# Splitting the weights of a two-block graph network on ScalarE and VectorE, and the second block's first scores as x(Wa) on TensorE

## The edit

GpSimd keeps only the twelve pieces of the first weight. Of the 72 others, 40 (all of block 0's second weight and block 1's first) are split beside the counts, six per tile in six slots: the SyncE queue loads and stores them, ScalarE takes the high half in one instruction, and VectorE the low half one tile later, in one instruction. None is left in the eight heads. The 32 pieces of block 1's second weight are split in pairs in block 1, from its opening on.

The scores of block 1 no longer come from h. During the second layer's linear product VectorE forms the sums W a (48 row sums of 128 x 512), split into halves as `v1`. Eighteen small matmuls per tile of x (four columns each) give the four scores of a pair of heads: `pair_scores(0, ..)` behind each turned output tile, `pair_scores(1, ..)` behind each tile of head 0's features. Two rows of scores are stored together. VectorE's row sums on block 1's features are gone; its row maxima of head 0 start beside that head's features; and the first chunk of head 0 is multiplied tile by tile as the weights come.

```diff
-        N_EARLY = 30
-        N_LATE = len(JOBS) - N_EARLY
-        EARLY = [range(N_EARLY * t // T, N_EARLY * (t + 1) // T) for t in range(T)]
-        LATE = [range(N_EARLY + N_LATE * g // HA, N_EARLY + N_LATE * (g + 1) // HA) for g in range(HA)]
-
-        halves_early = hl_out[:, :, 0:1024].rearrange("p s (l n) -> p s l n", l=2)
-        halves_late = xt[:, :, :, :, :].rearrange("p a l k n -> p (a l k n)")[:, 0:2048].rearrange(
-            "p (s l n) -> p s l n", s=2, l=2)
-
-        def wsp(m):
-            return (halves_early if m < N_EARLY else halves_late)[:, m % 2]
+        N_A = N_W2A + HB * KF
+        SLOTS_A = 6
+        BATCH = [range(min(N_A, SLOTS_A * b), min(N_A, SLOTS_A * (b + 1))) for b in range(T)]
+        V_SLOTS = 4
+        V_STEP = [range(24 * t // T, 24 * (t + 1) // T) for t in range(T)]
+        LATE = [range(N_A + 2 * i, N_A + 2 * i + 2) for i in range(KB)]
+        LATE_AT = [LATE[i + 2] if i + 2 < KB else range(0) for i in range(KB)]
+        stage_a = hreg[:, 7 * 1024:].rearrange("p (s n) -> p s n", n=512)
+        halves_a = [hl_out[:, i, 0:1024].rearrange("p (l n) -> p l n", l=2) for i in range(2)]
+        halves_a += [zb[:, :].bitcast(F16)[:, i * 1024:(i + 1) * 1024].rearrange("p (l n) -> p l n", l=2) for i in range(2)]
+        halves_a += [nomask[:, 8 + i, 0:1024].bitcast(F16).rearrange("p (l n) -> p l n", l=2) for i in range(2)]
+        halves_b = arow1[:, :, :].rearrange("p a n -> p (a n)").bitcast(F16).rearrange("p (s l n) -> p s l n", s=2, l=2)
+        v_piece = hreg[:, 0:V_SLOTS * 512].rearrange("p (s n) -> p s n", n=512)
+        v_row = [arow1, stage]
+        def job(m):
+            rows, w, ap, to = JOBS[m]
+            if m < N_A:
+                return stage_a[0:rows, m % SLOTS_A, 0:w], halves_a[m % SLOTS_A][0:rows, :, 0:w], ap, to
+            return stage[0:rows, m % 2, 0:w], halves_b[0:rows, m % 2, :, 0:w], ap, to
...
-                nc.gpsimd.tensor_tensor(lo, stage[0:rows, n % 2, 0:w], hi, ALU.subtract).then_inc(w_lo, 1)
-                if n >= NW0:
-                    pool.wait_ge(w_lo, n + 1)
-                    pool.dma_start(to, wsp(m)[0:rows, :, 0:w]).then_inc(ws_stored[m % 2], 16)
...
+                nc.gpsimd.tensor_tensor(lo, stage[:, n % 2, 0:FH], hi, ALU.subtract).then_inc(w_lo, 1)
...
+            def load_job(m):
+
+                if m >= SLOTS_A:
+                    sp.wait_ge(job_lo, m - SLOTS_A + 1)
+                view, _, ap, _ = job(m)
+                sp.dma_start(view, ap).then_inc(job_in[m % SLOTS_A], 16)
+
+            def job_io(jobs):
+
+                for m in jobs:
+                    _, halves, _, to = job(m)
+                    sp.wait_ge(job_lo, m + 1)
+                    sp.dma_start(to, halves).then_inc(job_stored[m % SLOTS_A], 16)
+                    if m + SLOTS_A < N_A:
+                        load_job(m + SLOTS_A)
...
+            def load_v(j):
+
+                if j >= V_SLOTS:
+                    sp.wait_ge(v_sum, 2 * (j - V_SLOTS + 1))
+                if j % KF == 2 and j // KF in (1, 2):
+                    load_v_row(j // KF + 1)
+                sp.dma_start(v_piece[:, j % V_SLOTS, :], JOBS[N_W2A + j][2]).then_inc(v_in[j % V_SLOTS], 16)
+
+            for m in BATCH[0]:
+                load_job(m)
+            for b in range(T):
+                job_io(BATCH[b])
...
+            for j in range(24):
+                load_v(j)
+            sp.wait_ge(v_sum, 48)
+            for m in LATE[0]:
+                load_late(m)
...
+            def pair_scores(i, t, out):
+
+                if t == 0:
+                    pe.wait_ge(v1_ready, i + 1)
+                terms = [(j, lx, lv) for j in range(KF) for lx, lv in ((0, 0), (0, 1), (1, 0))]
+                for j, lx, lv in terms:
+                    last = nc.tensor.matmul(out, xt[:, t % 2, lx, j, :], v1[:, j, lv, i, :],
+                                            start=(j, lx, lv) == terms[0], stop=(j, lx, lv) == terms[-1])
+                last.then_inc(al1_done, 1)
...
+                    pe.wait_ge(xt_lo, 2 * T)
+                    pair_scores(0, T - 1, PS[0:P, 7, 300:304])
             def turn_y(d):
                 turn_x(T + d, ytile[0:P, d % 2, :], lambda: pe.wait_ge(y_done, d + 1))
+                if d >= 1:
+                    pair_scores(0, d - 1, PS[0:P, 7, 300:304])
...
                 head_features(0, t)
-            head_scores(0)
-            for t in range(3):
-                head_features(1, t)
+                if t == 0:
+                    pe.wait_ge(al1_used, T)
+                    turn_scores(G1, 2, 2)
+                if t >= 2:
+                    pe.wait_ge(al1_used, T + t - 1)
+                pair_scores(1, t, PS[0:P, t % 2, 0:4])
+            head_features(1, 0)
+            pe.wait_ge(al1_used, 2 * T)
             pe.wait_ge(alt_used, 2)
-            pe.wait_ge(lin_used_a, D2 + T + 2)
-            pe.wait_ge(lin_used_v, D2 + T + 2)
-            pe.wait_ge(al_sum, 2 * (D2 + 2))
-            turn_m(G1)
-            pe.wait_ge(mt_used, rows(G1))
-            for t in range(3, T + 5):
+            turn_scores(G1 + 2, 2, 2)
+            turn_m(G1, 3)
+            for t in range(1, T + 5):
                 if t < T:
                     head_features(1, t)
                 if t >= 5:
+                    if t == 5:
+                        pe.wait_ge(alt_used, 3)
+                        pe.wait_ge(mt_used, rows(G1))
                     chunk(0, -1, t - 5)
-            head_scores(1)
+                    chunk(0, 0, t - 5)
             for k in range(HB):
...
             def split_jobs(jobs):
                 for m in jobs:
-                    rows, w, _, _ = JOBS[m]
-                    if m == N_EARLY:
-                        act.wait_ge(lin_done, T)
-                    if m >= 2:
-                        act.wait_ge(ws_stored[m % 2], 16 * (m // 2))
-                    high_piece(NW0 + m, wsp(m)[0:rows, 0, 0:w], stage[0:rows, m % 2, 0:w])
+                    view, halves, _, _ = job(m)
+                    if m == N_A:
+                        act.wait_ge(v_sum, 48)
+                    halves_free(act, m)
+                    piece_in(act, m)
+                    nc.scalar.activation(halves[:, 0], view, ACT.Copy, scale=W_SCALE).then_inc(job_hi, 1)
+
+            def scores_in(i, t, src):
+
+                act.wait_ge(al1_done, i * T + t + 1)
+                nc.scalar.activation(al[0:P, :, G1 + 2 * i:G1 + 2 * i + 2, t], src.rearrange("p (a h) -> p a h", a=2),
+                                     ACT.Copy, scale=1.0 / W_SCALE).then_inc(al1_used, 1)
...
-                split_jobs(EARLY[b])
-            scores_out(HA, 0)
+                split_jobs(BATCH[b])
+            scores_out(HA, 0, 7)
...
-                if g < HA:
-                    split_jobs(LATE[g])
...
             for t in range(T):
                 head_high(0, t)
-            scores_out(1, 1)
-            for t in range(2):
-                head_high(1, t)
-            m_out(G1)
-            weights_of(G1, lambda t: head_high(1, t + 2) if t + 2 < T else None)
+                if t == 0:
+                    scores_out(2, 1, 2)
+                scores_in(1, t, PS[0:P, t % 2, 0:4])
+                if t in (3, 7):
+                    split_jobs(LATE[t // 4])
+            head_high(1, 0)
+            scores_out(2, 2, 2)
+            m_out(G1, 3)
+            weights_of(G1, lambda t: head_high(1, t + 1) if t + 1 < T else None)
...
+            def split_jobs(jobs):
+                for m in jobs:
+                    view, halves, _, _ = job(m)
+                    dve.wait_ge(job_hi, m + 1)
+                    nc.vector.scalar_tensor_tensor(out=halves[:, 1], in0=view, scalar=W_SCALE, in1=halves[:, 0],
+                                                   op0=ALU.mult, op1=ALU.subtract).then_inc(job_lo, 1)
+
+            def weight_sums(js):
+                for j in js:
+                    k, i = j // KF, j // (2 * KF)
+                    dve.wait_ge(v_row_in[k % 2], 32 * (k // 2 + 1))
+                    dve.wait_ge(v_in[j % V_SLOTS], 16 * (j // V_SLOTS + 1))
+                    for a in range(2):
+                        if j:
+                            dve.wait_ge(v_sum, 2 * j + a - 1)
+                        nc.vector.tensor_tensor_reduce(out=junk_v[:, a], in0=v_piece[:, j % V_SLOTS, :],
+                                                       in1=v_row[k % 2][:, a, :], scale=W_SCALE, scalar=0.0,
+                                                       op0=ALU.mult, op1=ALU.add,
+                                                       accum_out=v1_f[:, k, a, j % KF:j % KF + 1]).then_inc(v_sum, 1)
+                    if j % (2 * KF) == 2 * KF - 1:
+                        dve.wait_ge(v_sum, 2 * j + 2)
+                        sums_ = v1_f[:, 2 * i:2 * i + 2].rearrange("p h a k -> p k a h")
+                        high, low = [v1[:, :, l, i, :].rearrange("p k (a h) -> p k a h", a=2) for l in range(2)]
```

(156 more changed lines are left out.)

94 lines of the change are left out of this document (47 added, 47 removed).

## What the kernel has to compute

```python
h = (x @ W).reshape(N, heads, d_out)
as_n = jnp.einsum('nhd,hd->nh', h, a_src)
ad_n = jnp.einsum('nhd,hd->nh', h, a_dst)
e = leaky_relu(as_n[src] + ad_n[dst], 0.2)
e_max = segment_max(e, dst); ex = exp(e - e_max[dst])
alpha = ex / (segment_sum(ex, dst)[dst] + 1e-16)
out = segment_sum(alpha[:, :, None] * h[src], dst)   # + bias
# block: h = layer1(x, 4 heads x 512); h = elu(h); y = layer2(h, 1 head x 768)
# x = layernorm(x + y), twice: block 0, then block 1
```

## Baseline

| stretch of the profiled execution, us | stage | length | PE busy | DVE busy | ACT busy | POOL busy |
|---|---|---|---|---|---|---|
| 60 to 252 | counts, first linear layer | 192.0 | 162.85 | 147.24 | 89.79 | 71.43 |
| 345 to 750 | heads 1 to 7 | 405.0 | 229.66 | 345.23 | 184.94 | 85.98 |
| 750 to 820 | second layer's linear product | 70.0 | 61.97 | 19.21 | 6.69 | 5.14 |
| 893 to 985 | output tiles of block 0 | 92.0 | 86.51 | 52.64 | 10.71 | 5.64 |
| 1000 to 1070 | block 1, features of head 0 | 70.0 | 55.15 | 35.76 | 7.43 | 8.57 |
| 1090 to 1152 | its first weights | 62.0 | 39.02 | 55.49 | 29.71 | 4.79 |
| 1152 to 1217 | its first chunks | 65.0 | 64.94 | 29.53 | 15.60 | 0.00 |

### Its profile

How to read it: one execution, slowest core, us unless ns; L and a number is a source line. 1 busy time by engine, 2 the same in 40 slices (tenths; PEclk the granted TensorE clock), 3 DMA queues, 4 the chain that set the end, 5 groups by cost and what they waited for, 6 DMA issues and landing times.

```text
span 1908.0 us, 20513 instructions
## 1 busy us (share of the span) xinstructions
PE 1429.9 (75%) x7193; PEld 959.6 (50%) x7193; DVE 1262.3 (66%) x1864; ACT 610.0 (32%) x781; POOL 267.2 (14%) x382
## 2 busy tenths in 40 slices
PE   6898804544566556977879369989989696999597
PEld 3666602222333324866755235545545254888486
DVE  7788739999899864269554595685784921113784
ACT  3345513444345343015011142442442521000420
POOL 7133421223211230000001010010000000000000
PEclk9999957776777677988989788999999698999799
DMA  3123333223222133111443221423422348111032
GB/s 88 39 60 89 102 86 94 90 91 100 69 75 62 55 105 68 41 50 34 120 145 103 74 93 26 80 80 71 77 59 55 88 37 149 65 65 44 1 85 86
DMA packets 86283, 142.99 MB, mean 75 GB/s; under 512 B 62626, under 2 KB 62938, under 8 KB 83484
## 3 DMA queue, kind: packets, MB, share of 16 engines
q0 software_dynamic: 21040, 93.42, 17.0%
q1 hardware_dynamic: 65160, 48.45, 11.7%
HBM read 101.12 MB, written 40.72 MB: 74 GB/s over the span
## 4 chain that ended last, share of the span: by engine, by line
PE 48%; DVE 29%; issue 7%; DMA 6%; ACT 6%; DVEq 1%; POOL 1%; ACTq 0%; POOLq 0%
PE PS L596 12%; PE PS L778 10%; DVE ring L1253 9%; PE PS L851 8%; PE PS L599 6%; PE PS L696 6%; DVE ring L1300 4%; DVE ring L1315 4%; DVE areg L1315 3%; PE PS L637 2%; DMA h1s<-hl_out 2%; DVE hl_out L1388 2%; DVE areg L1322 2%; ACT areg L996 1%; PE PS L721 1%
## 5 line engine op out<-in xcount | busy, mean ns | idle before, releaser
L696 PE MATMUL PS<-areg,hreg 125*128 125x375 f32 (+1 forms) x480 | 213.8, 599 | 76.0 <-DVE areg L1315 76.0
L851 PE MATMUL PS<-areg,hreg 125*128 125x375 f16 (+1 forms) x1440 | 261.9, 342 | 2.7 <-DVE ring L1343 2.7
L988 ACT ACTIVATE ring<-ring,al_low 125x1250 f32<-125x1250 f32 x140 | 186.9, 1335 | 183.0 <-DVE ring L1300 181.8
L1300 DVE SCALAR_TENSOR_TENSOR ring<-p_b,al_rest 125x1250 f32<-125x1250 f32 x140 | 212.0, 1522 | 40.1 <-DMA p_b<-p_rows 23.5
L778 PE MATMUL PS<-hreg,areg 125*125 125x385 f16 (+1 forms) x1200 | 207.2, 334 | 23.6 <-DVE areg L1322 23.6
L851 PEld LDWEIGHTS PS<-areg,hreg 125*128 125x128 f16 x1440 | 141.0, 98 | 117.8 <-DVE ring L1343 3.1
L778 PEld LDWEIGHTS PS<-hreg,areg 125*125 125x125 f16 x1200 | 166.4, 139 | 62.6 <-issue 19.1
L696 PEld LDWEIGHTS PS<-areg,hreg 125*128 125x128 f32 x480 | 100.6, 219 | 170.5 <-issue 100.4
L1253 DVE CUSTOM_DVE_ANT_0 ring<-wbuf,nomask 125x1250 bf16<-125x1250 f32 x80 | 139.3, 1803 | 25.9 <-DMA wbuf<-as_rows 25.7
L596 PE MATMUL PS<-areg,ring 128*125 128x384 f16 (+1 forms) x680 | 145.5, 334 | 9.2 <-DMA ring<-h1s 8.0
L1402 DVE SCALAR_TENSOR_TENSOR hreg<-PS,hreg 125x768 f16<-125x768 f32 x20 | 19.2, 958 | 183.8 <-ACT hreg L1091 183.8
(11 more groups left out here) (186 smaller groups left out, 2256.9 us busy)
## 6 DMA issues: line engine op xcount, KB each, us to landing
xt<-x1t POOLq DMA_DIRECT2D x40, 375.0 KB, 3.3
p_b<-p_rows SPq DMA_DIRECT2D x12, 1220.7 KB
h1s<-hl_out SPq DMA_DIRECT2D x32, 312.5 KB, 8.9
ring<-h1s POOLq DMA_DIRECT2D x9, 1000.0 KB, 5.1
stage<-in_L_gnn_W POOLq DMA_DIRECT2D x44, 192.0 KB, 2.9
stage<-in_L_gnn_W POOLq DMA_DIRECT2D x24, 256.0 KB, 4.2
w2b_s<-xt POOLq DMA_DIRECT2D x32, 192.0 KB, 2.4
wbuf<-as_rows SPq DMA_DIRECT2D x8, 610.4 KB
```

Of the source, the lines that this page charges most:

```text
L696: last = nc.tensor.matmul(PS[:, bank + q, 0:w], h0[0:P, t, g, :], a32[0:P, t, c:c + w], start=t == 0, stop=t == T - 1)
L851: last = nc.tensor.matmul(PS[:, bank + q, 0:w], lhs, ahl[0:P, l, t, c:c + w], start=t == 0 and i == 0, stop=t == T - 1 and i == len(terms) ...
L988: nc.scalar.activation(ring[0:P, j % 2, :], ring[0:P, j % 2, :], ACT.Exp, bias=al_low[0:P, g % 2, t:t + 1]).then_inc(exp_done, 1)
L1300: nc.vector.scalar_tensor_tensor(out=ring[0:P, j % 2, :], in0=p_b[0:P, 0, :], scalar=al_rest[0:P, g % 2, t:t + 1], in1=p_b[0:P, 1, :], op0 ...
```

## Measured

Run time went down by 2.5%.

The changed kernel takes 1861.45 us (median of four runs, 1854.61 to 1863.93) against 1905.93 us (1903.74 to 1909.84) for the kernel before beside it: a ratio of 0.9747, 95% interval 0.9716 to 0.9778. The profiled executions have spans of 1858.0 and 1908.0 us. Between the same events in the two traces the 50 us divide as follows.

The account below looks back on a forecast made before the run. Bounds by stage: TensorE and ScalarE's splitting in turns beside the counts, VectorE in the eight heads, TensorE in block 0's output tiles. Terms -28 - 14 - 15 + 6 + 18 - 24 - 7 = -64 us gave 1843 us, range 1812 to 1872.

Parts of the forecast that it names:

- 38 us for both in the heads: Block 0's eight heads: 28 us back without GpSimd's subtractions slowing row maxima, 10 from ScalarE no longer waiting for pieces.
- Later heads: Heads of block 1 after its opening: predicted to take 7 us less.
- Counts: Stage beside the counts: 15 us less, with 40 ScalarE piece instructions instead of 60, though VectorE gets 40 low halves.
- The maxima of the first two heads: Around block 0's first head, before its weights: 4 us less from ScalarE no longer waiting for pieces.
- Sums W a: Block 0's second layer: sums mostly hide under the linear product, but the last tile's six delay the scores, 6 us more.
- Output tiles: Block 0's output tiles, where TensorE is full: ten sets of eighteen small matmuls at about 2 us, 18 us more.
- Opening of block 1: Block 1's opening: 24 us less, as VectorE's weights lack two sums per tile and the first chunk's matmuls are hidden.
- The early row of scores: Block 1's opening: little gain by itself, as the second matmul set delays the maxima's turn and p_b's broadcast lies between.
- the first chunk hidden under the weights: Block 1's opening: the first chunk's 16 us of matmuls hidden under VectorE's weights, within the 24 us less.

## Review

### Why the prediction was right, and which of its terms were not

The forecast was 1843 us with a range of 1812 to 1872; 1861.45 us lies inside it, and the change made the kernel faster by 44.5 us where 63 were forecast. The mechanism in the heads was right. That the total came so near owes something to luck, as errors elsewhere cancel.

- **Main cause: the heads no longer carry weight pieces.** The prediction said that GpSimd's subtractions stretch VectorE's row maxima and that ScalarE's waits for pieces let VectorE idle, and gave 38 us for both in the heads; the stretch fell by 39.7 us, from 442.4 to 402.6. With the pieces taken out of the heads of the old kernel and split nowhere else, and nothing more changed, the time fell from 1906.88 to 1862.49 us, a ratio of 0.9758 where the whole change has 0.9747. Of the 39.7 us, the maxima are 26 (60 x (1888 - 1455) ns from the first weight on), and VectorE's idle time behind ScalarE fell by 11.4 (26.9 to 15.5 us), which was read from the traces and not run by itself. With GpSimd made to subtract again in the changed kernel, with no transfers and nobody waiting, a maximum beside a subtraction took 2.15 us instead of 1.45, their mean rose from 1455 to 1860 ns, and the kernel took 0.016 of the old time, 30 us, more. The Trainium skill bears on this in "SBUF — State Buffer", section "Who interferes with whom": a VectorE instruction with two inputs in SBUF contends with a GpSimd instruction that reads SBUF. By that rule, these maxima (row and mask, both in SBUF) should be stretched, and the trace agrees: 2.15 against 1.45 us.
- **The step that failed: "Later heads: 7 us less".** From block 1's first ELU to its second layer the change made the kernel 14.1 us slower. The prediction priced VectorE's relief there and gave no price to the 32 pieces that moved in. Without 28 of them this stretch took 402.2 us instead of 440.8, so the pieces cost 38.6 there. With all instructions for them but without their loads and stores it took 410.9 us: 29.9 of the 38.6 are transfers, 8.6 the instructions. Loads with two slots, queued behind each ELU's stores and needed at the next ELU, leave ScalarE idle for 76.2 us over fourteen ELUs. The relief was also larger than forecast: without the pieces the stretch is 24.5 us shorter than the old kernel's 426.7, 13.0 through less idle time of TensorE, which no longer waits for VectorE's row sums, and 11.5 through matmuls that TensorE has done before the stretch begins.
- **Counts: 15 us forecast, 4.8 measured.** TensorE was busy for 162.85 us of the 192.1 between 60 us and the end of the stage before, and for 163.77 of 187.35 after. If TensorE is the bound there, it hides most of ScalarE's waits for pieces; no run took this stage apart. VectorE's 40 low halves cost little: from 60 to 247 us it was busy for 150.53 us against 147.24, as its other instructions there became shorter (one group of 128x1250 from 606 to 546 ns). GpSimd was busy there for 4.07 us instead of 69.13, but what shortened them was not run by itself. The maxima of the first two heads gave 6.0 us where 4 were forecast.
- **Sums W a: 6 us slower forecast, 6.9 measured** for the second layer up to its first output product. VectorE was busy for 30.2 us more until the weights begin (74.71 against 44.56), so most of the 48 sums hide there.
- **Output tiles: 18 us slower forecast, 8.3 measured.** The price of a set of eighteen small matmuls, 2 us, was taken from ten tiny float32 matmuls elsewhere. In the middle of the stage a set took 1.15 us, and a tile's period rose from 10.5 to 11.6 us; only at the ends, where TensorE's granted clock was down (0.50 from 955 to 965 us, 1.00 from 900 to 935 us), did it take 2.03.
- **Opening of block 1: 24 us less forecast, 27.1 measured, but for other reasons.** The early row of scores was to gain little; the stretch from the last turned tile to the first weight fell by 13.4 us (96.0 to 82.6 us). As the chain reads, the second set of small matmuls took 0.99 us a tile there, not 2, and the maxima ran beside the features; this was not run by itself. From the first weight to the first ELU the forecast put the whole 24 us, 16 of them for the first chunk hidden under the weights; 13.7 were measured. With that chunk put back behind the weights the stretch grew by 4.4 us only, because VectorE's maxima of the next head then end just before the ELU anyway. The remaining 9.3 us fit the two sums per tile that VectorE no longer does; that part was not run by itself either.

The terms add up to -64 us as forecast and to -50 us between the two profiles. The later heads and the counts came out 31 us worse than forecast, the output tiles, the opening, the heads and their first maxima 17 us better.

### What to carry to other kernels

Side work on GpSimd was not free here, where VectorE is the bound: look at the mean of one VectorE instruction with and without GpSimd beside it (here 1865 against 1455 ns) before calling an engine idle. Work that moves out of one stage has to be priced in the stage that takes it, with its transfers: two slots refilled just after use cost a round trip at every use, even where the instructions themselves cost little (8.6 us against 29.9). An engine's waits in a stage that another engine seems to bound are worth less than their length (the counts gave 4.8 us where 15 were forecast). And where a trace is divided at an event of one engine, look how far the others are at that event: TensorE was 11.5 us ahead at the first ELU, which looks like a gain of the stretch behind it.

### What the runs showed of the hardware that was not expected

Six subtractions of GpSimd took 12.48 us beside the maxima, 2.08 each, the same period as the maxima's (385.58, 387.67, ... us), as if one of each went through in turn, and each maximum was longer by 0.70 us. In the old kernel the shortest such subtraction took 0.90 us.

Eighteen matmuls with four columns and their own weights took 0.99 us in block 1's opening, 55 ns each, and 1.83 us behind the last output tiles. The difference goes with TensorE's granted clock: it was 0.50, which is 1.2 GHz, from 955 to 965 us, after TensorE had been busy for 5.96 of the 10 us before, and 1.00, which is 2.4 GHz, from 970 us on, after 5 us in which it was busy throughout.

On the SyncE queue the store of an ELU's low halves usually took 0.36 to 0.45 us to issue in block 1's chunks. About 7 us behind each of the three broadcasts of `p_b` it took 2.52, 2.01 and 2.11 us, and the store of a piece right after it 3.04, 4.00 and 3.48 us. The old kernel stores no pieces there, and its store of low halves 3 to 4 us behind each broadcast took 6.67, 6.66 and 5.24 us. So the pieces' stores are not what makes it long; that the broadcast is (one took 15.04 us in block 1's opening) was not run by itself.
